# A graph and linear attention block on one core: features kept in PSUM, and group sums placed as two 16-bit parts

**Trace summary.** How to read it: one execution, slowest core, us unless ns; L and a number is a source line. 1 busy time by engine, 2 the same in 40 slices (tenths; PEclk the granted TensorE clock), 3 DMA queues, 4 the chain that set the end, 5 groups by cost and what they waited for, 6 DMA issues and landing times. The chain is left out here.

```text
span 1650.6 us, 27434 instructions
## 1 busy us (share of the span) xinstructions
PE 1474.0 (89%) x8552; PEld 653.2 (40%) x8552; DVE 1148.8 (70%) x2243; ACT 706.1 (43%) x1143; POOL 894.0 (54%) x883
## 2 busy tenths in 40 slices
PE   4988889999999998989989999989996999889995
PEld 2444433333333333434434444434433444643331
DVE  7978545666656655588878788868877666357776
ACT  5787533333333332234333333333435667334443
POOL 1003177777777777767777777777763444100000
PEclk9999989999999999989999999999997999999997
DMA  7899688888888888767777777777766435426663
GB/s 238 289 323 326 232 256 260 258 260 268 251 258 262 259 258 289 233 196 222 223 218 228 224 228 224 228 247 228 219 197 212 157 152 207 151 93 223 225 232 139
DMA packets 163487, 379.44 MB, mean 230 GB/s; under 512 B 26437, under 2 KB 32215, under 8 KB 163363
## 3 DMA queue, kind: packets, MB, share of 16 engines
q0 software_dynamic: 62720, 205.57, 41.1%
q1 hardware_dynamic: 99923, 171.27, 30.1%
q10 hardware_dynamic: 720, 1.06, 0.2%
HBM read 300.77 MB, written 78.23 MB: 230 GB/s over the span
## 5 line engine op out<-in xcount | busy, mean ns | idle before, releaser
L1083 POOL DMA_INDIRECT rows<-y_rows,idxT x516 | 517.5, 1003 | 174.7 <-issue 166.2
L1417 DVE SCALAR_TENSOR_TENSOR acc<-bank,maskt,acc 128x512 f32 x392 | 275.9, 746 | 179.1 <-PE bank L1972 134.9
L848 ACT ACTIVATE mb<-bank,ones,ncols 128x512 f32<-128x512 f32 x98 | 76.3, 779 | 372.8 <-PE bank L1861 372.8
L1972 PE MATMUL bank<-part,plc 128*128 128x512 f32 x392 | 212.2, 624 | 0.7 <-ACT part L842 0.7
L842 ACT COPY part<-bank 128x512 f32<-128x512 f32 x196 | 113.0, 576 | 166.9 <-PE bank L1962 165.7
L1861 PE MATMUL bank<-Wg,xtb 128*128 128x512 f16 x588 | 137.7, 385 | 15.3 <-DVE xtb L1354 6.9
L1962 PE MATMUL bank<-rows,hots 128*32 128x512 f16 x1548 | 114.5, 402 | 35.8 <-DMA rows<-y_rows,idxT 30.1
L1861 PE MATMUL bank<-Wk,xta 128*128 128x512 f16 x588 | 140.4, 390 | 0.0
L1861 PE MATMUL bank<-KVP,qT 128*128 128x512 f16 x588 | 137.1, 384 | 0.0
L1861 PE MATMUL bank<-Wq,xta 128*128 128x512 f16 x588 | 136.5, 383 | 0.0
L1861 PE MATMUL bank<-ztg,G 128*128 128x512 f16 (+1 forms) x624 | 135.3, 369 | 0.0
(11 more groups left out here) (314 smaller groups left out, 2416.0 us busy)
## 6 DMA issues: line engine op xcount, KB each, us to landing
xta<-xt_rows SPq DMA_DIRECT2D x98, 256.0 KB, 3.9
x_rows<-xhl SPq DMA_DIRECT2D x49, 256.0 KB, 3.6
xt_rows<-xtb SPq DMA_DIRECT2D x49, 256.0 KB, 3.7
y_rows<-yb SPq DMA_DIRECT2D x49, 256.0 KB, 3.5
xr<-x_rows SPq DMA_DIRECT2D x49, 256.0 KB, 4.2
z_rows<-zn SPq DMA_DIRECT2D x49, 256.0 KB, 2.0
zt_rows<-ztg SPq DMA_DIRECT2D x49, 256.0 KB, 2.0
zq<-z_rows SPq DMA_DIRECT2D x49, 256.0 KB, 2.7
```

Source lines behind the costliest of these rows:

```text
L848: nc.scalar.activation(mb[:, :], of[:, :], ACT.Relu, scale=ncols[:, col:col + 1], bias=ones[:, 0:1]).then_inc(f_min, 1)
L1083: pool.indirect_dma_start(out=row_slot(s, k).rearrange("p a d -> p (a d)"), out_offset=None, in_=y_rows, in_offset=bass.IndirectOffsetOnAx ...
L1417: nc.vector.scalar_tensor_tensor(out=flat(acc, tile + m), in0=placed_bank(s)[:, :], scalar=maskt[:, m, s:s + 1], in1=flat(acc, tile + m), ...
L1972: nc.tensor.matmul(placed_bank(s)[:, :], plc[:, s // WG % 3, s % WG, :], part32[:, s % 2, :], start=True, stop=True).then_inc(placed, 1)
```

**Starting point.**

| what | value |
|---|---|
| time, median of 3 runs | 1652.35 us (1644.36 to 1652.63) |
| profiled execution | 1652.45 us, span 1650.6 us |
| PE busy | 1474.0 us (89%) |
| VectorE (DVE) busy | 1148.8 us (70%) |
| GpSimd (POOL) busy | 894.0 us (54%) |
| ScalarE (ACT) busy | 706.1 us (43%) |
| gathers, 784 of them | 1003 ns (516 of them) and 1023 ns (88 of them) on average |
| placing matmuls L1972 | 212.2 us busy, 392 records of 624 ns |
| copy of the sum, L842 | 113.0 us busy, 196 of 576 ns |

**Task.**

```python
xn = layernorm(x)
# graph part
support = segment_sum(edge_weight[:, None] * xn[src], dst)       # 100,000 gathered rows
gnn = support @ Wg + bg
# linear attention, 8 heads of 64, f = elu + 1
q, k, v = f(xn @ Wq + bq), f(xn @ Wk + bk), xn @ Wv + bv
kv = sum_s k[s] (x) v[s];  z = 1 / (q . k.sum(0))
mix = (q @ kv * z) @ Wp + bp
x = x + gnn + mix
x = x + ffn(layernorm(x))                                        # small gated network
```

**Change tried.** Three things. The sum of a group is written as two 16-bit parts, the high one by ScalarE and the low one by VectorE, both read from PSUM, and two 16-bit matmuls place them; the one-hot matrices for it become 16-bit and are made by one operation per group. The features of keys and queries are written back to their PSUM bank in place of SBUF, and all that used the SBUF copy reads the bank, so a key product waits for `k_low` and `k_summed` and `k_lower` and `k_sum` run in the step of `k_whole`. The `scales` of a quad of tiles come first in their step of the head and the tail.

```diff
 keep_part (ScalarE)
-                nc.scalar.copy(part32[:, s % 2, :], edge_bank(s)[:, :]).then_inc(part_kept, 1)
+                nc.scalar.activation(phl[:, s % 2, 0, :], edge_bank(s)[:, :], ACT.Copy, scale=PART).then_inc(part_high, 1)
 part_lower (VectorE, new, called each step right after add_group)
+                dve.wait_ge(part_high, s + 1)
+                at_least(dve, placed, s - 1)
+                nc.vector.scalar_tensor_tensor(out=phl[:, s % 2, 1, :], in0=edge_bank(s)[:, :], scalar=PART,
+                                               in1=phl[:, s % 2, 0, :], op0=ALU.mult, op1=ALU.subtract).then_inc(part_low, 1)
 place (TensorE)
-                pe.wait_ge(part_kept, s + 1)
+                pe.wait_ge(part_low, s + 1)
...
-                nc.tensor.matmul(placed_bank(s)[:, :], plc[:, s // WG % 3, s % WG, :], part32[:, s % 2, :],
-                                 start=True, stop=True).then_inc(placed, 1)
+                accumulate(placed_bank(s)[:, :], [(plc[:, s // WG % 3, s % WG, :], phl[:, s % 2, h, :]) for h in range(2)]
+                           ).then_inc(placed, 1)
 place_pair (VectorE)
-                nc.vector.tensor_tensor(plc[:, w % 3].rearrange("p g m -> p m g"), iota128[:, :, :],
-                                        tgt[:, WG * w:WG * w + WG].rearrange("p (a g) -> p a g", a=1).broadcast_to([P, P, WG]),
-                                        ALU.is_equal).then_inc(placing, 1)
+                for m in range(WG):
+                    s = WG * w + m
+                    ins = nc.vector.tensor_scalar(plc[:, w % 3, m, :], iota16[:, :], tgt[:, s:s + 1], None, ALU.is_equal)
+                ins.then_inc(placing, 1)
 k_whole (q_whole alike; q_times_sum, q_sums, q_share, q_lower, k_lower, k_sum and both high parts read the bank too)
-                at_least(dve, k_high, t - 1)
-                at_least(dve, k_low, t - 1)
-                at_least(dve, k_summed, t - 1)
-                nc.vector.scalar_tensor_tensor(out=kf[:, b, :], in0=bank[5][:, :], scalar=cols[:, 1:2], in1=mb[:, :],
+                nc.vector.scalar_tensor_tensor(out=bank[5][:, :], in0=bank[5][:, :], scalar=cols[:, 1:2], in1=mb[:, :],
                                                op0=ALU.mult, op1=ALU.max).then_inc(f_used, 1)
 k_product (TensorE)
-                at_least(pe, f_used, t)
+                at_least(pe, k_low, t)
+                at_least(pe, k_summed, t)
 order of VectorE in a step
-                for slot_of, after, work in ((k_slot, 2, k_sum), (k_slot, 2, k_lower), (q_slot, 2, q_lower)):
+                for slot_of, after, work in ((q_slot, 2, q_lower),):
...
-                for slot_of, after, work in ((k_slot, 1, k_whole), (q_slot, 1, q_shares)):
+                for slot_of, after, work in ((k_slot, 1, k_whole), (k_slot, 1, k_lower), (k_slot, 1, k_sum), (q_slot, 1, q_shares)):
 head_tick and tail_tick (VectorE)
+                group_work(head, g, j, scales, 3)
                 group_work(head, g, j, first_half, 0)
...
-                group_work(head, g, j, scales, 3)
```

More of the change, by code:

```diff
@@ L60 @@
 OUTSIDE = float(1 << 20)
+PART, WEIGHT = float(2.0 ** -14), float(2.0 ** -8)
 QS = float(1 << 14)
@@ L213, in build @@
         mscale = put("mscale", [P, 1], F32)
+        wscale = put("wscale", [P, 1], F32)
         uns = put("uns", [P, 1], F32)
@@ L230, in build @@
         wlT = put("wlT", [P, NSG], F16)
-        tgt = put("tgt", [P, NGR], F16)
+        tgt = put("tgt", [P, NGR], F32)
         maskt = put("maskt", [P, 2, NGR], F32)
@@ L234, in build @@
         tileof = put("tileof", [1, NGR], I32)
-        iota128 = put("iota128", [P, P, WG], F16)
         iota32 = put("iota32", [P, W, WS], F16)
@@ L248, in build @@
         KVP16 = over(rV, ("KVP16", [P, 2, C, D], F16))
-        qk, qs, qhl, kvt = over(
-            rA, ("qk", [P, D], F32), ("qs", [P, D], F32), ("qhl", [P, 2, D], F16), ("kvt", [P, C, P], F32))
+        qhl, kvt = over(rA + 8 * D, ("qhl", [P, 2, D], F16), ("kvt", [P, C, P], F32))
         qT = over(rP, ("qT", [P, 2, 2, C, P], F16))
@@ L268, in build @@
             rG, ("xhl", [P, 4, 2, D], F16), ("xtb", [P, 2, 2, C, P], F16), ("yb", [P, 2, 2, D], F16))
-        kf, ksacc, mb, xta, hots, plc, part32 = over(
-            rW, ("kf", [P, 2, D], F32), ("ksacc", [P, D], F32), ("mb", [P, D], F32), ("xta", [P, 2, 2, C, P], F16),
-            ("hots", [P, 3, 2, W, WS], F16), ("plc", [P, 3, WG, P], F32), ("part32", [P, 2, D], F32))
+        ksacc, mb, xta, hots, plc, phl = over(
+            rW + 8 * D, ("ksacc", [P, D], F32), ("mb", [P, D], F32), ("xta", [P, 2, 2, C, P], F16),
+            ("hots", [P, 3, 2, W, WS], F16), ("plc", [P, 3, WG, P], F16), ("phl", [P, 2, 2, D], F16))
         tabu, idxu, hotu, colu, tabcu, whu, wlu = over(
@@ L353, in build @@
         gathered = [sem(f"gathered{q}") for q in range(RING + 2)]
-        partial_done, part_kept, placed, edge_added = (sem(n) for n in (
-            "partial_done", "part_kept", "placed", "edge_added"))
+        partial_done, part_high, part_low, placed, edge_added = (sem(n) for n in (
+            "partial_done", "part_high", "part_low", "placed", "edge_added"))
         xt_in = [sem(f"xt_in{b}") for b in range(2)]
         f_done, f_min, f_exp, f_used, m_done = (sem(n) for n in ("f_done", "f_min", "f_exp", "f_used", "m_done"))
-        k_high, k_low, k_summed = sem("k_high"), sem("k_low"), sem("k_summed")
+        f_high, k_low, k_summed = sem("f_high"), sem("k_low"), sem("k_summed")
         ks_done, ks_out, m_out, m_turned, mt_out = (sem(n) for n in ("ks_done", "ks_out", "m_out", "m_turned", "mt_out"))
@@ L362, in build @@
             "kv_done", "kv_out", "kvp_done", "kvp_out", "kvp_low", "max_turned", "max_row"))
-        q_summed, q_scaled, q_high, q_low, q_turned, q_out, mix_done, mix_added = (sem(n) for n in (
-            "q_summed", "q_scaled", "q_high", "q_low", "q_turned", "q_out", "mix_done", "mix_added"))
+        q_summed, q_scaled, q_low, q_turned, q_out, mix_done, mix_added = (sem(n) for n in (
+            "q_summed", "q_scaled", "q_low", "q_turned", "q_out", "mix_done", "mix_added"))
         graw_loaded = sem("graw_loaded")
@@ L763, in edge_highs @@
                     to, of = turned_edges(whT[:, :], 2, h)
-                    ins = nc.scalar.activation(to, of, ACT.Copy, scale=scf[:, 3:4])
+                    ins = nc.scalar.activation(to, of, ACT.Copy, scale=wscale[:, 0:1])
                 ins.then_inc(tabled, 1)
@@ L858, in k_higher @@
                 at_least(act, m_done, t - 1)
-                nc.scalar.activation(kh[:, t % 2, :], kf[:, t % 2, :], ACT.Copy, scale=scf[:, 5:6]).then_inc(k_high, 1)
+                nc.scalar.activation(kh[:, t % 2, :], bank[5][:, :], ACT.Copy, scale=scf[:, 5:6]).then_inc(f_high, 1)
             def q_higher(t):
@@ L863, in q_higher @@
                 at_least(act, q_turned, t)
-                nc.scalar.activation(qhl[:, 0, :], qs[:, :], ACT.Copy, scale=QS).then_inc(q_high, 1)
+                nc.scalar.activation(qhl[:, 0, :], q_bank(t)[:, :], ACT.Copy, scale=QS).then_inc(f_high, 1)
             def q_outward(t):
@@ L888, in _ @@
             act.wait_ge(y_low, T)
-            act.wait_ge(pool_set, 21)
+            act.wait_ge(pool_set, 20)
             for s in range(K_FIRST, SLOTS_END):
-                for slot_of, after, work in ((k_slot, 1, k_feature), (q_slot, 1, q_feature), (k_slot, 2, k_higher),
-                                             (q_slot, 2, q_higher)):
+                for slot_of, after, work in ((k_slot, 1, k_feature), (q_slot, 1, q_feature), (q_slot, 2, q_higher)):
                     t = tile_of(slot_of, s - after)
@@ L902, in _ @@
                 keep_part(s)
+                t = tile_of(k_slot, s - 1)
+                if t is not None:
+                    k_higher(t)
                 t = tile_of(q_slot, s - 3)
@@ L1021, in _ @@
                       allow_small_or_imprecise_dtypes=True).then_inc(pool_set, 1)
-            pool.iota(iota128[:, :, :], pattern=[[1, P], [0, WG]], base=0, channel_multiplier=0,
-                      allow_small_or_imprecise_dtypes=True).then_inc(pool_set, 1)
-            pool.wait_ge(pool_set, 16)
+            pool.wait_ge(pool_set, 15)
             for m in (ident, ident16):
@@ L1027, in _ @@
                                    pattern=[[-1, P]], channel_multiplier=1).then_inc(pool_set, 1)
-            pool.wait_ge(pool_set, 18)
+            pool.wait_ge(pool_set, 17)
             for b in range(2):
                 pool.memset(headmask[b * HD:(b + 1) * HD, b * HD:(b + 1) * HD], 1.0).then_inc(pool_set, 1)
-            pool.wait_ge(pool_set, 20)
+            pool.wait_ge(pool_set, 19)
             pool.nop(nofuse=True).then_inc(consts_made, 1)
@@ L1250, in edge_targets @@
                     powers(3, 1, link)
+                    link(nc.vector.tensor_scalar(wscale[:, :], scf[:, 3:4], WEIGHT, None, ALU.mult))
                     link(nc.vector.tensor_tensor(cols[:, 3:4], invf[:, 3:4], invf[:, 4:5], ALU.mult))
```

(50 more changed lines are left out.)

**Predicted.** GpSimd's gathers were taken to set the group stage's pace. Cheaper placing -6, VectorE's added work among the queries +6, shorter key gathers -6 and earlier scales -4 sum to -10 us: 1643 us, range 1612 to 1672.

**Effect.** New time over old: 1.0266, so slower.

The changed kernel takes 1696.17 us (median of 9 runs) against 1652.49 us (10 runs) on the same chips: ratio 1.0266, 95% interval 1.0241 to 1.0291, so slower by 44 us. The profiled executions span 1695.2 and 1650.6 us.

A forecast was written before the change was run, and what follows sets the result against it.

The forecast's parts named there:

- GpSimd sets the pace: Group stage: gathers with 0.30 us issue each fill 199.6 of 200 us, among the keys 179.5 of 180.
- Placing gets cheaper, off the path: Placing on TensorE: two 16-bit matmuls save some 120 us of TensorE, of which 6 us of GpSimd's waiting counts.
- the low part priced as VectorE's busy time, and only among the queries: Query part: VectorE's work, issue and gaps make a pair about 10.7 us, so 48 pairs lose some 6 us.
- The strongest way to slower: Among the queries: VectorE is full, ordering stalls make a pair 11.3 us, giving 1672 us; chance of slower 0.27.
- 16 us of forecast gains: Whole kernel: 6 us from cheaper placing, 6 from shorter key gathers, 4 from earlier scales.
- Shorter gathers: Among the keys: with features in PSUM, GpSimd's gathers shorten by 15 ns, saving 6 us.
- Scales first: Tail and head: earlier scales save part of ScalarE's 8.5 us tail wait and a little in the head, 4 us together.

**Why the prediction was wrong.**

The main cause of the 44 us: TensorE may place a group's sum only once VectorE has made its low part, and VectorE, which works in order, comes to it only after the feature work of the query (or key) and two adds, while the next query (or key) product stands behind the placing on TensorE. That closes a loop, of 10.6 us for two groups among the queries at full clock, in which every delay counts. TensorE waited 169 us for the low part. With the low part moved ahead of the adds, and the same work, the kernel took 1627.1 us; with no low part made, and the high part placed in both matmuls, 1599.3 us; with the two-part placing alone added to the kernel before, 1694.2 us. The time was lost among the keys, 12.4 us, and among the queries, 43.0 us; the stage behind them gave 11.9 us back.

- **GpSimd sets the pace.** True of the kernel before, where 153 gathers with 0.30 us each filled 199.6 of 200 us. Not of the changed one: the same sum is 171 us, and GpSimd waited 107 us for TensorE to free its buffers, where it had waited 10 us (8.5 us of it in the row that the prediction used). The forecast took it that a bound which is not touched stays the bound.
- **Placing gets cheaper, off the path.** Cheaper, but less than forecast, and worthless: a 16-bit placing matmul took 389 ns and a float32 one 624 ns, so not under half, and the placing fell from 212 to 120 us busy, by 92 us and not 120. The 6 us that were to come of it did not; TensorE idled instead.
- **The step that failed: the low part priced as VectorE's busy time, and only among the queries.** The prediction put VectorE's busy time and gaps at 10.6 us a pair of groups, called the pair 10.7 us against 10.55, and so lost 6 us among the queries (48 x 0.15 is 7) and nothing among the keys. The busy terms were about right: 0.68 us for a low part, 0.2 us given back by the one-hot matrices (0.61 to 0.41 us a pair), under 0.01 us for each operation that now read PSUM. The usual pair at full clock was right too, 10.6 us. What was left out is where the operation stands. The old copy waited for ScalarE, which was idle most of the time; the new one waits for VectorE, busy 170 of 200 us among the queries, at the end of its queue. So the keys grew by 12.4 us though VectorE was busy only 126 of 180 us there; with the low part ahead of the adds they took 458.0 us and not 484.6. Among the queries the mean pair was 11.19 us against 10.37, 48 x 0.82 = 39 us. Of these some 11 us are 10.6 against the old mean: the kernel before made up for its delays with pairs of 8.5 to 9.7 us, and the loop allows none under 10.5. The other 28 us are pairs longer than 10.6, most of them by the clock.
- **Slow clock was not in the sum.** From the first to the last query feature the granted clock stood at 0.50 for some 54 us in all, where it had been 14. Eight pairs of 48 took 1.69 us longer, 13.5 us together, as the clock fell to 1.2 GHz inside the query product after TensorE had idled for its input; four more long pairs (13.7, 13.7, 13.8 and 12.4 us) have such a product too, and with them it is 25 us over 10.6 us a pair. With the low part first there was no fall from 820 to 1080 us.
- **The strongest way to slower had the right mechanism, and in part a lucky number.** With VectorE full among the queries, it named stalls of order (low part before placing) and 11.3 us a pair, close to the mean of 11.19. But the usual pair took 10.6 us, and the slow clock, which it did not name, made most of the difference between 10.6 and 11.19. It gave 1672 us, as it kept 16 us of forecast gains, among them those of the keys; the keys grew by 12.4 us instead.
- **Shorter gathers.** Right in kind and too small: 15 ns was forecast for the gathers of the keys, and 42 ns came (993 to 951 ns); over all, the largest group went from 1003 to 948 ns. 55 ns over 784 gathers are 43 us, but only a kernel in which GpSimd sets the pace can collect them. With the placing put back, and features in PSUM and earlier scales left in, the time fell by 46 us against the kernel before, and the keys and queries together by 41 us. The Trainium skill, "GPSIMD Engine Reference", section Specifications, says that GpSimd shares its SBUF interfaces with VectorE and contends with VectorE instructions that have two SBUF inputs; the runs agree for the 128x512 features, 1002 ns with them in SBUF and 951 ns with them in PSUM. Not every such instruction shows it: in the kernel before, the 34 gathers that overlapped the product of `qk` and `rden` by 0.45 us or more took 1336 ns on average, and the 42 that so overlapped `q_lower`, which has two SBUF inputs too, 959 ns.
- **Scales first.** 4 us were forecast, from the tail and a little from the head. Normalising the 49 tiles of the tail (first to last `zh`) took 157.6 us and not 164.7; in the four experiments it was 157.7, 158.6 and 158.1 us with scales first and 163.8 us with scales last. So it gave 7 us there. The head gained nothing that shows: the first gather started at 204.1 us and not 203.0, and between 203.3 and 206.3 us in the four others. The tail as a whole shrank by 11.9 us; the other 4.8 us came behind the last `zh`, where the kernel before took 239.6 us and the five others 228.3 to 234.9, the one with scales last 230.1. So they are not put down to the change.

On the clock, the Trainium skill, "TensorE: Matmul & The Clock Gate", section "What's actually happening", says that a gate sets the matmul clock by how busy TensorE has recently been. The trace agrees: TensorE was busy 83% of the span and not 89%, and its mean clock was 0.953 and not 0.968; with the placing put back it was busy 92%, at 0.977.

Open: why the clock fell in only one pair of three to five, though TensorE idled about 1.8 us before the placing in the others too; and why gathers beside `q_lower` were not longer.

**What to carry to other kernels.**

Before work moves from a waiting engine to one with a queue, write down who waits for it and what stands ahead of it in that queue; an operation of 0.7 us put behind 4 to 5 us of other work, on the way to an in-order engine's next job, can close a loop that no sum of busy time shows. Look for it also where the engine is far from full, as among the keys here. Then try the order first: here swapping two calls was worth 69 us. And split a change that has parts: features in PSUM with earlier scales were worth 46 us alone, and the two-part placing, 42 us slower alone, undid it.

**What the runs showed of the hardware.**

- A gather of 128 rows by GpSimd took 1003 ns on average with VectorE's 128x512 float32 features in SBUF, and 948 to 951 ns with them in PSUM. Single ones beside a product of two SBUF operands took 1.38 us. VectorE's own operations hardly changed: its product with the key sum took 693 ns from SBUF and 700 ns in PSUM.
- A TensorE that waits more ran at a lower clock: with idle times of 1.8 us before placing, the clock of the changed kernel fell to 0.50 for some 3 us in every third to fifth pair, and the query product in it took 1.69 us longer. With 1.4 us of idle time there it did not fall from 820 to 1080 us. That the length of the idle time made the difference is likely, but no run changed it alone.
